# Up projections of an expert layer by Strassen's seven block products, on one Trainium2 core

## The diff under test

The hidden layer is cut into two halves of 512 (four groups of 128 in each), the channels into two halves of 128, and the tokens into two halves of 512. A group g of 128 hidden values in both halves then needs seven block products of 128 x 128 by 128 x 512 instead of eight, three matmuls each (P with a group and a number). The sums of weight blocks that this takes are formed once at the start on GpSimd; the sums of token blocks are formed in every row on VectorE (F) in the buffer xp of the transposed row, rounded by ScalarE (FH) and completed by VectorE (FL). Products accumulate in two banks, `chain` and `sums`; ScalarE copies a bank into the other one (K) or to SBUF (W, O), and VectorE adds a bank and a kept copy (Y, J). Each of the four pairs of query tiles has an accumulator bank of its own. Scores and small jobs share the other two banks, and small jobs also use the bank of `chain`; which bank a job gets is worked out when the program is built, from the order. The gates are loaded unit by unit. The order of all work is another.

```diff
+FRONT = """
+X0 N3 T0 X1 N2 XS T3 T1 T2 V1 V7 B0 V6 V5 B1 F B2 V4 V0 V2 V3 B3 C0 C1 B4 B5 C2 C3 Q0 B6 FH2 B7 Q1 Q3 Q2 G
+"""
+FIRST = """
+B8 S0 FH1 E0 FH3 FL2 FL1 I0 FL3 Z0 FH4 P01 P06 FL4 W0 PT00 S1 P05 P02 O0 U0 E1 H0 I1 P03 U1 A0 L0 Z1 P07 Y0 PT10 U2
+H1 S2 P04 D0 L1 J0 E2 I2 Z2 A1 P11 H2 M+04 M+48 N+0 D1 K1 L2 PT20 P16 U3 W1 H3 S3 P15 L3 N+2 D2 P12 U4 O1 T+0 E3 D3
+H4 P13 U5 I3 H5 P17 L4 L5 Z3 N+1 V+1 Y1 A2 T+2 D4 PT30 D5 U6 P14 J1 H6 L6 S4 N+3 P21 D6 U7 K2 P26 E4 P22 H7 U8 T+3
+I4 V+0 T+1 Z4 A3 V+5 W2 L7 V+6 V+7 V+4 P25 PT41 D7 O2 H8 F+ PT40 P23 S5 V+3 E5 L8 U9 H9 I5 A4 P27 Y2 L9 U10 V+2 Z5
+D8 P24 J2 PT50 PT51 H10 D9 P31 L10 C+0 C+1 K3 S6 P36 U11 FH+2 W3 D10 E6 P32 U12 I6 H11 A5 L11 Z6 P37 C+2 H12 PT60
+PT61 FL+2 P35 D11 O3 L12 FH+1 P33 C+3 U13 H13 S7 E7 D12 FL+1 Y3 A6 FH+3 L13 I7 G+ P34 U14 H14 J3 FH+4 L14 U15 FL+3
+FL+4 D13 Z7 Q+0 H15 D14 L15 R2 PT70 Q+1 PT71 D15 R0 R1
+"""
+ROW = """
+Q3 P01 K0 M+04 Q2 P06 P02 W0 S0 E0 U0 H0 P05 I0 A-7 N+0 Z0 L0 O0 R-3 PT00 S1 P03 P07 U1 E1 Y0 I1 U2 T+0 H1 Z1 L1 D0
+H2 A0 P04 J0 PT10 S2 N+1 D1 E2 L2 I2 P11 M+48 K1 V+0 A1 T+1 Z2 P16 W1 U3 D2 P12 U4 PT20 H3 H4 L3 P15 S3 O1 V+2 N+2
+E3 L4 I3 V+1 Z3 D3 P17 Y1 P13 U5 T+2 A2 PT30 H5 P14 D4 L5 J1 S4 U6 E4 D5 H6 N+3 P21 U7 A3 I4 K2 L6 H7 V+5 L7 T+3 P26
+D6 P22 U8 F+ W2 V+4 H8 V+7 L8 P25 P27 D7 O2 Y2 Z4 V+6 PT41 P23 D8 U9 H9 U10 L9 P24 J2 H10 PT40 Q+0 U11 D9 L10 V+3 S5
+P31 C+0 K3 D10 P32 E5 P36 I5 H11 C+1 U12 C+2 W3 Z5 H12 L11 Q+1 A4 PT50 P35 PT51 L12 FH+2 C+3 D11 S6 P37 O3 E6 P33 Y3
+U13 H13 I6 U14 Z6 L13 FH+1 D12 A5 P34 FL+2 J3 G+ PT61 D13 H14 U15 FH+3 FL+1 L14 PT60 H15 S7 FL+3 FH+4 E7 D14 L15 I7
+FL+4 Z7 A6 R2 D15 R0 R1 PT70 PT71
+"""
+RING_BANKS = 0, 1, 2
...
+GROUPS = 4
+FACTORS = 7
+PIECES = FACTORS + 2
+SUMS = {1: 5, 2: 6, 3: 7, 4: 4}
+HALF_OF = (0, 1, 1, 0)
...
+def freed_by(work):
+    if work[0] == "S":
+        return "E", work[1], work[2]
+    if work[0] == "P":
+        return ("U", work[1], 4 * work[2]) if work[3] == 1 else ("J", work[1], work[2])
+    return work
+def assign_banks():
+    place = {work: n for n, work in enumerate(WORK)}
+    free_at, user, taken, before = [-1] * 6, [None] * 6, {}, {}
+    def longest_free(banks, n):
+        free = [b for b in banks if free_at[b] < n]
+        assert free, (WORK[n], free_at, n)
+        return min(free, key=lambda b: free_at[b])
+    for n, work in enumerate(WORK):
+        if work[0] == "S":
+            banks = (1, 2) if work[2] >= NT // 2 else (longest_free((1, 2), n),)
+        elif work in RING_NUMBER:
+            banks = longest_free((1, 2, 4, 5) if work in START else RING_BANKS, n),
+        elif work[0] == "P" and work[3] in (1, 7):
+            banks = 0,
+        else:
+            continue
+        assert all(free_at[b] < n for b in banks), (work, [user[b] for b in banks])
+        taken[work], before[work] = banks, [user[b] for b in banks if user[b]]
+        for b in banks:
+            free_at[b], user[b] = place[freed_by(work)], work
+    return taken, before, max(RING_NUMBER[user[b]] for b in (4, 5))
+BANKS, BANK_BEFORE, LAST_IN_ACC = assign_banks()
...
+        s1_raw, s3_raw = prob[:, 0:TOK], prob[:, TOK:2 * TOK]
+        s2_raw, s4_raw = raw[:, 0:TOK], raw[:, TOK:2 * TOK]
+        up_sums = [(s1_raw, up_block(1, 0), up_block(1, 1), ALU.add),
+                   (s3_raw, up_block(0, 0), up_block(1, 0), ALU.subtract),
+                   (s2_raw, s1_raw, up_block(0, 0), ALU.subtract),
+                   (s4_raw, up_block(0, 1), s2_raw, ALU.subtract)]
...
+        def raw_sum(r, n):
+            pairs = xp[:].rearrange("p (k t) d -> p k (t d)", k=NBLK)
+            pair, part = {1: (2, 0), 2: (0, 0), 3: (2, 1), 4: (0, 1)}[n]
+            return pairs[:, pair:pair + 2, part * D:(part + 1) * D]
...
-        ps_s = psum("ps_s", [P, 2, 512])
-        ps_ring = [psum(f"ps_ring{i}", [P, 512])[:] for i in range(2)] + [ps_s[:, i] for i in range(2)]
-        ps_acc = psum("ps_acc", [P, 2, 2, D])
-        ps_u = [psum(f"ps_u{i}", [P, TOK]) for i in range(2)]
...
+        ps = psum("ps", [P, 4, 512])
+        ps_acc = psum("ps_acc", [P, NBLK, 2, D])
+        chain, sums = ps[:, 0], ps[:, 3]
...
+            def spread_gates(r, u):
+                g, n = u // 4, u % 4
+                tok = slice(HALF_OF[n] * TOK, (HALF_OF[n] + 1) * TOK)
                 for half in range(2):
-                    chunks, tok = slice(k % 2 * UPB, (k % 2 + 1) * UPB), slice(k // 2 * TOK, (k // 2 + 1) * TOK)
-                    src = gate_dram.rearrange("(c h) s -> h c s", h=2)[half:half + 1, chunks, tok]
-                    sp.dma_start(gates[half * ES:(half + 1) * ES, k],
-                                 src.to_broadcast([ES, UPB, TOK])).then_inc(gates_in[k], 16)
+                    e = 2 * (g + (4 * (n // 2))) + half
+                    src = gate_dram[r % 2][e:e + 1, tok]
+                    sp.dma_start(gates[half * ES:(half + 1) * ES, n],
+                                 src.to_broadcast([ES, TOK])).then_inc(gates_in[n], 16)
+            def next_gates(r, u):
+                sp.wait_ge(h_ready, NU * r + u + 1)
+                if u + 4 < NU:
+                    spread_gates(r, u + 4)
+                elif r + 1 < NB:
+                    spread_gates(r + 1, u + 4 - NU)
...
-                more = r + 1 < NB
+                for u in range(4):
+                    next_gates(r, u)
+                if r:
+                    store(r - 1, 3)
+                    for k in (2, 0, 1, 3):
+                        next_residual(r - 1, k)
+                for u in range(4, 12):
+                    next_gates(r, u)
+                if r + 1 < NB:
+                    write_gates(r + 1)
+                for u in range(12, 16):
+                    next_gates(r, u)
                 if r + 2 < NB:
-                    sp.wait_ge(ring_full, job_done("T", r + 1, NBLK - 1))
+                    sp.wait_ge(sum_lo, 4 * (r + 2))
                     load_ahead(r + 2, slice(0, NT), xp_in)
-                store(r, 0)
-                if more:
-                    next_residual(r, 0)
-                store(r, 1)
-                if more:
-                    next_residual(r, 1)
-                    for k in range(NBLK):
-                        wait_apart(sp, gates_in[k], 32 * (r + 1), passed)
-                    write_gates(r + 1)
-                    wait_apart(sp, scratch_in, 16 * (r + 2), passed)
-                    for k in range(NBLK):
-                        next_gates(r, k)
-                for k in (2, 3):
+                for k in (2, 0, 1):
                     store(r, k)
...
+            for n, (to, a, b, op) in enumerate(up_sums):
+                if n > 1:
+                    pool.wait_ge(weight_sums, n)
+                nc.gpsimd.tensor_tensor(to, a, b, op).then_inc(weight_sums, 1)
+            for n in range(PIECES):
+                experts_low(n)
...
+                    copy(raw_sum(r, 2 - j // 2)[:, j % 2], bank[:, 0:D])
...
+            def seed(r, g):
+                act.wait_ge(products, product_done(r, g, 1))
+                act.wait_ge(h_ready, NU * r + 4 * g - 2)
+                copy(sums, chain).then_inc(seeded, 1)
+            def keep_sum(r, g):
+                act.wait_ge(products, product_done(r, g, 6))
+                if r or g:
+                    act.wait_ge(sum21, GROUPS * r + g)
+                copy(kept[:, 0], sums).then_inc(sum_kept, 1)
+            def keep_second(r, g):
+                act.wait_ge(products, product_done(r, g, 5))
+                copy(kept[:, 1], sums).then_inc(second_kept, 1)
+            def round_sum(r, n):
+                act.wait_ge(raw_ready, r + 1)
+                if r:
+                    act.wait_ge(products, product_done(r - 1, GROUPS - 1, SUMS[n]))
+                copy(ts_hi[:, n - 1].rearrange("p (a b) -> p a b", a=2), raw_sum(r, n)).then_inc(sum_hi, 1)
...
+                ins = nc.vector.tensor_tensor(lo, src, hi.bitcast(F32), ALU.subtract)
+                if kind == "T":
+                    h, b = job[2] // 2, job[2] % 2
+                    ins = nc.vector.tensor_tensor(raw_sum(r, 4 - h)[:, b], bank[:, D:2 * D], raw_sum(r, 2 - h)[:, b],
+                                                  ALU.subtract)
+                ins.then_inc(ring_free, 1)
+            def form_sums(r):
+                dve.wait_ge(ring_free, turned(r, 0, NBLK))
+                nc.vector.tensor_tensor(raw_sum(r, 1), raw_sum(r, 1), raw_sum(r, 2), ALU.subtract)
+                nc.vector.tensor_tensor(raw_sum(r, 4), raw_sum(r, 4), raw_sum(r, 3), ALU.subtract)
+                nc.vector.tensor_tensor(raw_sum(r, 2), raw_sum(r, 3), raw_sum(r, 2), ALU.add).then_inc(raw_ready, 1)
+            def sum_low(r, n):
+                dve.wait_ge(sum_hi, LOW_NUMBER["FL", r, n])
+                part = (slice(None), n - 1)
+                split = lambda a: a.rearrange("p (a b) -> p a b", a=2)
+                nc.vector.tensor_tensor(split(ts_lo[part]), raw_sum(r, n), split(ts_hi[part]).bitcast(F32),
```

(184 more changed lines are left out.)

147 lines of the change are left out of this document (80 added, 67 removed), and 3 rows, old and new, of the table START.

## The program it belongs to

```python
xn = _layernorm(x, axis=-1)
# attention: B, S, D = 16, 1024, 256, one head of 256
q, k, v = xn @ Wq, xn @ Wk, xn @ Wv
scores = q @ k.T / sqrt(d_k)                      # causal: -inf above the diagonal
attn = softmax(scores) @ v
# experts: N_EXPERTS = 16, EXPERT_SIZE = 64, K = 4
sel_probs = _sigmoid(xn @ expert_sel.T)
_, sel_index = jax.lax.top_k(sel_probs, K)
sel_val = sel_probs at sel_index, divided by its sum, times route_scale
scores_all = jax.nn.relu(jnp.einsum('btd,edh->bteh', xn, keys))
ffn = sum over the selected of sel_val * (scores_all @ values)
x = x + attn + ffn
```

## Baseline

| | |
|---|---|
| median of 3 runs | 1455.15 us (1454.9 to 1456.35) |
| the profiled execution | 1456.71 us, span 1454.9 us |
| TensorE (PE) busy in the span | 1426.2 us, 98%, 9496 matmuls |
| VectorE (DVE) busy | 937.4 us, 64% |
| ScalarE (ACT) busy | 568.5 us, 39% |
| GpSimd (POOL) busy | 44.6 us, 3% |
| chain that ended last | PE 96%, DVE 2%, ACT 1% |

### Its profile

The page is one execution under the profiler, slowest core; times in us unless marked ns, Lnnn a source line. Parts: engine busy times, 40 slices in busy tenths (PEclk is TensorE's granted clock), DMA queues, the critical chain, the costliest instruction groups (busy, mean ns, idle before and its releaser), DMA issues.

```text
span 1454.9 us, 24015 instructions
## 1 busy us (share of the span) xinstructions
PE 1426.2 (98%) x9496; PEld 1322.2 (91%) x9496; DVE 937.4 (64%) x2354; ACT 568.5 (39%) x1224; POOL 44.6 (3%) x42
## 2 busy tenths in 40 slices
PE   6799999999999999999999999999999999999998
PEld 5698999999999999999999999999999999999998
DVE  5566666666766667676666766667666666766554
ACT  3333433334433343433334333444333334343333
POOL 3000000000000000000000000000000000000000
PEclk9899999999999999999999999999999999999999
DMA  5416125251331624126151241613316141260510
GB/s 180 108 59 139 31 68 116 58 140 56 77 82 59 147 59 100 48 65 141 59 125 51 70 108 59 140 59 78 77 59 147 59 107 41 69 136 30 125 37 16
DMA packets 91265, 123.08 MB, mean 85 GB/s; under 512 B 4881, under 2 KB 58129, under 8 KB 91153
## 3 DMA queue, kind: packets, MB, share of 16 engines
q1 hardware_dynamic: 91152, 121.54, 33.5%
HBM read 103.69 MB, written 17.83 MB: 84 GB/s over the span
## 4 chain that ended last, share of the span: by engine, by line
PE 96%; DVE 2%; ACT 1%; issue 0%; DMA 0%; DVEq 0%
PE ps_acc L824 8%; PE ps_acc L820 8%; PE ps_acc L822 8%; PE ps_u L716 8%; PE ps_u L717 8%; PE ps_u L718 8%; PE ps_s L718 5%; PE ps_s L716 5%; PE ps_s L717 5%; PE ps_acc L787 5%; PE ps_acc L789 5%; PE ps_acc L788 5%; PE ps_ring L737 4%; PE ps_ring L717 4%; PE ps_ring L716 4%; PE ps_ring L718 4%
## 5 line engine op out<-in xcount | busy, mean ns | idle before, releaser
L824 PE MATMUL ps_acc<-dn_hi,h_lo 128*128 128x256 f32 x1024 | 289.6, 283 | 0.0
L820 PE MATMUL ps_acc<-dn_hi,h_hi 128*128 128x256 f32 x1024 | 289.2, 282 | 0.0
L822 PE MATMUL ps_acc<-dn_lo,h_hi 128*128 128x256 f32 x1024 | 288.9, 282 | 0.0
L620 DVE TENSOR_TENSOR h_lo<-hid,h_hi 128x512 fp32r<-128x512 f32 x256 | 177.3, 693 | 137.2 <-ACT h_hi L478 128.0
L614 DVE SCALAR_TENSOR_TENSOR hid<-ps_u,gates 128x512 f32<-128x512 f32 x256 | 176.4, 689 | 100.4 <-PE ps_u L718 97.0
L478 ACT ACTIVATE h_hi<-hid 128x512 fp32r<-128x512 f32 x256 | 161.4, 630 | 202.0 <-DVE hid L614 202.0
L504 ACT ACTIVATE prob<-ps_s,neg_max 128x128 f32<-128x128 f32 (+7 forms) x128 | 95.0, 742 | 330.1 <-DVE neg_max L639 330.1
L716 PE MATMUL ps_u<-xt_hi,up_hi 128*128 128x512 f32 x512 | 203.6, 398 | 0.0
L717 PE MATMUL ps_u<-xt_lo,up_hi 128*128 128x512 f32 x512 | 201.0, 393 | 0.0
L718 PE MATMUL ps_u<-xt_hi,up_lo 128*128 128x512 f32 x512 | 200.4, 391 | 0.0
L820 PEld LDWEIGHTS ps_acc<-dn_hi,h_hi 128*128 128x128 f32 x1024 | 194.9, 190 | 5.5 <-DVE h_lo L620 0.5
(11 more groups left out here) (95 smaller groups left out, 2425.4 us busy)
## 6 DMA issues: line engine op xcount, KB each, us to landing
gates<-gate_scratch SPq DMA_DIRECT2D x128, 512.0 KB, 12.1
xres<-in_x SPq DMA_DIRECT2D x64, 256.0 KB, 2.8
out<-xres SPq DMA_DIRECT2D x64, 256.0 KB, 3.3
xp<-in_x SPq DMA_DIRECT2D x15, 1024.0 KB, 5.8
gates<-in_keys SPq DMA_DIRECT2D x1, 1024.0 KB, 8.4
gates<-in_values SPq DMA_DIRECT2D x1, 1024.0 KB, 10.9
gate_scratch<-gate_t SPq DMA_DIRECT2D x16, 64.0 KB, 1.5
xp<-in_x SPq DMA_DIRECT2D x1, 768.0 KB, 5.0
```

What stands on the lines that cost most here:

```text
L620: nc.vector.tensor_tensor(h_lo[:, u % 2], hid[:, u % 2], h_hi[:, u % 2].bitcast(F32), ALU.subtract).then_inc(h_low, 1)
L820: nc.tensor.matmul(to, hi, dn_hi[:, hc], start=opens and t == 0, stop=False, skip_group_check=True)
L822: nc.tensor.matmul(to, hi, dn_lo[:, hc], start=False, stop=False, skip_group_check=True)
L824: ins = nc.tensor.matmul(to, lo, dn_hi[:, hc], start=False, stop=closes, skip_group_check=True)
```

## Expected

TensorE was taken to bound the kernel: 1455.15 us less 44.5 us for removed matmuls, plus 6 us idle in the rows and 3 us at the start, gave 1419.7 us. Predicted: 1419 us, range 1407 to 1438.

## Timing with the edit

The kernel now needs 2.6% less time.

The changed kernel took 1419.15 us, median of 4 runs (1415.31 to 1421.18), beside 1455.75 us for the kernel before (1454.9 to 1457.03): a ratio of 0.9739, 95% interval 0.9723 to 0.9755, or 36.6 us less. The profiled execution took 1417.62 us, with a span of 1415.5 us.

The account below looks back on a forecast made before the run.

Parts of the forecast that it names:

- The price of a matmul: Up projection on TensorE: each removed matmul saves its 0.232 us issue interval, twelve 2.78 us a row, 44.5 us in 16 rows.
- VectorE and ScalarE were not to become the bound: Each row: new work up to 13.2 and 12.6 us, making about 71 and 47 us of an 85 us row.
- the strongest way to a slower kernel: Half of sixteen copies or additions per row uncovered: about 5 us a row, 80 us in all, about 1490 us; slower 0.10.
- 6 us of TensorE idle in the rows: Products waiting for a seeded bank, a kept bank or a sum: 0.4 us of TensorE idle a row, 6 us.
- 3 us more idle at the start for GpSimd's doubled work: At the start GpSimd's weight work grows to 18 us from 9.4 us; 3 us more TensorE idle allowed.
- small terms: Allowances for TensorE idle: 6 us in the rows and 3 us at the start.

## Review

### Why the prediction was right

The main cause of the outcome: TensorE bounds both kernels, and it issues 84 instead of 96 up matmuls a row. A row fell from 88.20 to 85.47 us, and with one product in each group computed twice it was 88.21 us again and the kernel took 1456.1 us, as before the change.

- The price of a matmul was to be its issue interval of 0.232 us, not its duration of 0.39 us: 2.78 us a row, 44.5 us in all. Measured: 2.73 us a row, 43.7 us. With one matmul left out in twelve of its sixteen units the kernel before took 42.2 us less, with none of the new work. Had the durations been taken, twelve times 0.39 us, the forecast would have been 75 us less.
- VectorE and ScalarE were not to become the bound: 71 and 47 us of an 85 us row by upper bounds. Measured: 67.3 and 43.9 us. With every addition made twice the kernel took 1421.0 us, with every copy made twice 1420.6 us, against 1419.2: the strongest way to a slower kernel, uncovered copies at 5 us a row, is not there: a clean row grew by 0.2 and 0.3 us.
- 6 us of TensorE idle in the rows, from products that wait for a bank that ScalarE fills or a copy that it keeps: about the right size, put in the wrong place. In most rows there is none. Between the first and the last row two profiles of the changed kernel show 2.1 and 6.5 us (0.0 before), and the stops follow VectorE's waits for the load of the next row. That load starts late: its buffer holds the sums until they are used up, and SyncE issues eight gate loads ahead of it. With the statistics that read it one place later in VectorE's order the kernel took 1415.0 and 1412.5 us, 4 to 7 us less; how much of this is the wait and how much a first row that differs from run to run stays open.
- The last row was not in the sum: TensorE idles 6.8 us in it instead of 3.7; the difference is two stops of 1.5 and 1.7 us.
- 3 us more idle at the start for GpSimd's doubled work: not there against the kernel before. Up to the second row TensorE was idle for 23.3 us, before for 25.0. Yet without GpSimd's four sums the kernel took 1411.5 us, about 7 us less, all of it before the second row; how much of that is GpSimd's work and how much a first row that differs from run to run stays open. The forecast counted GpSimd's time, not what it does to VectorE (below).
- Together 9 us were allowed and about 7 us given back (43.7 less 36.6), so that the sum came out at 1419 us with its small terms wrongly explained. That it met the median so closely is partly luck: runs of the changed kernel differ by 6 us (1415.3 to 1421.2), in a second measurement by 8.5 us, those of the kernel before by 2 us.

### What to carry to other kernels

On an engine that is busy all the time, price removed matmuls by the distance of their starts in the timeline, and test the price by putting the same count back. When new data lives in a buffer that a load will refill, look for the wait at that load's first reader, and for what is issued ahead of the load: here there was no wait behind the first row before and one in each row after, and with the reader a single place later the medians were 4 to 7 us lower. Look at the last row by itself: it had the same 3.2 us of stops in every profile. Take work away evenly when a count is tested: the same twelve matmuls, taken from four units only, hid a third of the gain.

### What was not expected of the hardware

At the start of the changed kernel some instructions of VectorE stop beside GpSimd: sums of two tensors in SBUF, and small ones with scalars; those that read PSUM do not. VectorE there: a low part read from PSUM, two of the three sums (all from SBUF), and a tiny instruction.

```profile
19.68 0.68 DVE L673 TENSOR_TENSOR xt_lo<-ps_acc,xt_hi 128x512 fp32r<-128x512 f32 x1
...
24.04 0.68 DVE L683 TENSOR_TENSOR xp<-xp 128x512 f32<-128x512 f32 x1
24.64 1.79 DVE L684 TENSOR_TENSOR xp<-xp 128x512 f32<-128x512 f32 x1
...
36.06 2.19 DVE L785 TENSOR_SCALAR gate_max<-gate_sum 128x8 f32<-128x8 f32 x1
```

GpSimd in the same stretch:

```profile
19.20 1.28 POOL L497 TENSOR_TENSOR gates<-xres,gates 128x512 f32<-128x512 f32 x1
...
24.26 1.62 POOL L485 TENSOR_TENSOR up_lo<-prob,up_hi 128x512 fp32r<-128x512 f32 x1 [0.19 <-ACT up_hi L508]
...
35.88 2.34 POOL L485 TENSOR_TENSOR dn_lo<-kept,dn_hi 128x1024 fp32r<-128x1024 f32 x1 [0.56 <-ACT dn_hi L508]
```

The low part at 19.68 us takes its usual 0.68 us while GpSimd works. So does the sum at 24.04, which began 0.22 us before GpSimd's instruction; here it is GpSimd's that is longer, 1.62 us instead of 1.28. The instruction of 128x8 elements ends at 38.25 us, with GpSimd's at 38.22; in the kernel before it had taken 0.17 us with no GpSimd work beside it:

```profile
28.81 0.17 DVE L668 TENSOR_SCALAR gate_max<-gate_sum 128x8 f32<-128x8 f32 x1
```

The sum of 1.79 us ends 0.55 us after GpSimd's instruction, which is about its own length without a stop (0.68 us). The Trainium skill, page "SBUF — State Buffer", section "SBUF: two separate sides", says that VectorE (with two SBUF inputs, or in a mode that uses two ports) and GpSimd share a pair of SBUF ports as an exclusive lock, and that the loser blocks until the other's instruction is over. The trace agrees: it shows a stop to GpSimd's end, not a shared rate. Which mode the instruction of 128x8 elements, with one tensor from SBUF, ran in is not shown.

The first matmul behind a group of transposes looks dear and is not (timeline of the kernel after):

```profile
793.32 0.60 PE L873 MATMUL ps<-ident,prob 128*128 128x128 f32 x4
793.68 0.48 PE L969 MATMUL ps<-ts_hi,up_hi 128*128 128x512 f32 x1
794.00 0.39 PE L970 MATMUL ps<-ts_lo,up_hi 128*128 128x512 f32 x1
794.23 0.40 PE L971 MATMUL ps<-ts_hi,up_lo 128*128 128x512 f32 x1
```

The next matmul starts 0.32 us behind it, and the one after that 0.23 us later: 0.09 us more. But the four transposes start 0.11 us apart, so that a fifth would have started at 793.76 us, and the matmul starts at 793.68, 0.08 us sooner. The two cancel. A row has 9 such places before and 15 after, and with 84 up matmuls it takes 85.50 us in the old order and 85.47 in the new one.
